# An audio tower with attention and experts: every product on 128 rows, and z in f16 halves

## What was changed

z is held three times: in fp32, and as an f16 high and low half. VectorE makes fp32, high and low of groups 0 and 2, ScalarE the high half and the fp32 of group 1, whose low half VectorE subtracts. `M` and `proj` become f16 halves too, made by ScalarE and GpSimd during the last steps of the convolutions. A product with z is then three f16 products in place of one in fp32. The ones, the bias rows, and the low halves of the weights' second parts get 128 rows, the bias rows with zeros beyond rows 0 and 32; the low halves' rows 64 to 127 now repeat the same weights, against the low half in rows 64 to 127 of `y_rest` and `mixed_turned_rest`. In the output projection that product moves behind the wait for the low halves. The load of ScalarE's table for Exp moves from ahead of the values' squares and copies to behind them.

```diff
@@ -1094,13 +1098,17 @@
                 if n == STEPS + 1:
 
                     act.wait_ge(qkv_made, 1)
-                    nc.scalar.activation(M[:, 0:D], join_q, ACT.Copy)
+                    nc.scalar.activation(M[:, 0:D], join_q, ACT.Copy).then_inc(qkv_kept, 1)
+                    nc.scalar.activation(MH[:, 0:D], join_q, ACT.Copy).then_inc(qkv_high, 1)
                     act.wait_ge(qkv_made, 2)
                     nc.scalar.activation(bias[:, 0:D], join_bias_q, ACT.Copy).then_inc(bias_rounded, 1)
                     act.wait_ge(qkv_made, 3)
                     nc.scalar.activation(bias[:, D:3 * D], join_bias_kv, ACT.Copy).then_inc(bias_rounded, 1)
                     act.wait_ge(qkv_made, 4)
-                    nc.scalar.activation(M[:, D:3 * D], join_kv, ACT.Copy)
+                    nc.scalar.activation(M[:, D:3 * D], join_kv, ACT.Copy).then_inc(qkv_kept, 1)
+                    nc.scalar.activation(MH[:, D:3 * D], join_kv, ACT.Copy).then_inc(qkv_high, 1)
+                    act.wait_ge(join_in, 16 * JOIN_LOADS)
+                    nc.scalar.activation(JH[:], wt["proj"][:], ACT.Copy).then_inc(proj_high, 1)
 
         second = slice(TAPS[1], TAPS[1] + TAPS[2])
 
...
@@ -1159,9 +1167,14 @@
             for n in sorted(SPLIT_STEPS):
                 for k in SPLIT_STEPS[n]:
                     _, hi, lo = splits[k]
-                    p = lo.shape[0]
                     pool.wait_ge(split_high, k + 1)
-                    nc.gpsimd.tensor_tensor(lo[:], raw[k][0:p], hi[0:p], ALU.subtract)
+                    nc.gpsimd.tensor_tensor(lo[:], raw[k][:], hi[:], ALU.subtract)
+            pool.wait_ge(qkv_kept, 2)
+            pool.wait_ge(qkv_high, 2)
+            nc.gpsimd.tensor_tensor(ML[:], M[:], MH[:], ALU.subtract)
+            pool.wait_ge(join_in, 16 * JOIN_LOADS)
+            pool.wait_ge(proj_high, 1)
+            nc.gpsimd.tensor_tensor(JL[:], wt["proj"][:], JH[:], ALU.subtract)
 
 
 
...
@@ -1173,7 +1186,8 @@
 GPOS = POS_PAD // GROUPS
 TOK = BATCH * GPOS
 NTOK = GROUPS * TOK
-BROWS = 33
+BROWS = 128
+LOW_ROW = 32
 HEADS, HD = 12, 16
 SLOT = 32
 CHUNK = 128 // SLOT
...
@@ -1198,6 +1212,7 @@
 VV_FAR = 60000.0
 
 FINAL_BANKS = (1, 2, 0)
+Z_HIGH = (("z_v", 2), ("z_a", 1), ("z_v", 4))
 KEPT = (4, 5)
 MIX_BANKS = (2, 0, 1)
 P0_BANKS = (0, 1)
...
@@ -1237,6 +1252,8 @@
         TA = sb("normed_tokens", [TOK, GROUPS, 128])
         h6 = sb("h6", [128, NTOK])
         z = sb("z", [128, NTOK])
+        ZH = sb("z_high", [128, NTOK], f16)
+        ZL = sb("z_low", [128, NTOK], f16)
         h0 = sb("resid", [TOK, GROUPS, D])
         r2 = sb("attn_scale", [TOK, 4])
         no_bias = sb("no_bias", [TOK, 1])
...
@@ -1354,27 +1371,34 @@
                 nc.tensor.transpose(B[FINAL_BANKS[g]][:, 0:TOK], TA[:, g, :], ident[:]).then_inc(S["fl_e"], 1)
 
 
+            def times_z(g, o, tokens, high, low, begins=True):
+
+                pe.wait_ge(S[Z_HIGH[g][0]], Z_HIGH[g][1])
+                nc.tensor.matmul(o, ZH[:, tokens], high, start=begins, stop=False)
+                nc.tensor.matmul(o, ZH[:, tokens], low, start=False, stop=False)
+                pe.wait_ge(S["z_low"], g + 1)
+                nc.tensor.matmul(o, ZL[:, tokens], high, start=False, stop=False)
+
             def keys_or_values(banks, cols):
                 for g in range(GROUPS):
-                    pe.wait_ge(S["z"], g + 1)
                     o = pair(banks, g)
-                    nc.tensor.matmul(o, z[:, g_cols(g)], M[:, cols], start=True, stop=False)
+                    times_z(g, o, g_cols(g), MH[:, cols], ML[:, cols])
                     nc.tensor.matmul(o, ones[:], bias[:, cols], start=False, stop=True).then_inc(S["qkv"], 1)
 
             keys_or_values((3, 2), slice(2 * D, 3 * D))
             for g in range(GROUPS):
                 o = pair(KEPT, g)
-                nc.tensor.matmul(o, z[:, g_cols(g)], wt["proj"][:], start=True, stop=False)
+                times_z(g, o, g_cols(g), JH[:], JL[:])
                 nc.tensor.matmul(o, ones[:], bias[:, 3 * D:4 * D], start=False, stop=True).then_inc(S["pj"], 1)
             keys_or_values((0, 1), slice(D, 2 * D))
             for g in range(GROUPS):
                 o = pair((6, 7), g)[0:GPOS, :]
-                nc.tensor.matmul(o, z[:, g * TOK:g * TOK + GPOS], M[:, 0:D], start=True, stop=False)
+                times_z(g, o, slice(g * TOK, g * TOK + GPOS), MH[:, 0:D], ML[:, 0:D])
                 nc.tensor.matmul(o, ones[:, 0:GPOS], bias[:, 0:D], start=False, stop=True).then_inc(S["qkv"], 1)
 
             def again(g):
 
-                nc.tensor.matmul(pair(KEPT, g), z[:, g_cols(g)], wt["proj"][:], start=(g != 1), stop=False)
+                times_z(g, pair(KEPT, g), g_cols(g), JH[:], JL[:], begins=(g != 1))
                 nc.tensor.matmul(pair(KEPT, g), ones[:], bias[:, 3 * D:4 * D], start=False, stop=False)
                 nc.tensor.matmul(pair(KEPT, g), ones[:], bias[:, 4 * D:5 * D], start=False, stop=False)
 
...
@@ -1477,8 +1501,8 @@
                 pe.wait_ge(S["ot_s"], 2 * (g + 1))
                 nc.tensor.matmul(o, XH[:, c], wt["woah"][:], start=False, stop=False)
                 nc.tensor.matmul(o, XH[:, c], wt["woal"][:], start=False, stop=False)
-                nc.tensor.matmul(o, XS[0:D2, c], wt["wobl"][:], start=False, stop=False)
                 pe.wait_ge(S["ot_l"], 2 * (g + 1))
+                nc.tensor.matmul(o, XS[:, c], wt["wobl"][:], start=False, stop=False)
                 nc.tensor.matmul(o, XL[:, c], wt["woah"][:], start=False, stop=False)
                 nc.tensor.matmul(o, XS[:, c], wt["wobh"][:], start=False, stop=(g != 0)).then_inc(S["op"], 1)
 
...
@@ -1521,7 +1545,7 @@
                     nc.tensor.matmul(o, wt[w + "ah"][:, e, :], YL[:], start=False, stop=False)
                     nc.tensor.matmul(o, wt[w + "al"][:, e, :], YH[:], start=False, stop=False)
                     nc.tensor.matmul(o, wt[w + "bh"][:, e, :], YS[:], start=False, stop=False)
-                    nc.tensor.matmul(o, wt[w + "bl"][:, e, :], YS[0:D2, :], start=False, stop=True).then_inc(S[done], 1)
+                    nc.tensor.matmul(o, wt[w + "bl"][:, e, :], YS[:], start=False, stop=True).then_inc(S[done], 1)
 
             def expert_out(n):
                 e = EXPERT_ORDER[n]
...
@@ -1562,11 +1586,9 @@
 
             A(h6[:].rearrange("c (g b j) -> c b g j", g=GROUPS, b=BATCH),
               B[2][:, 0:NTOK].rearrange("c (b g j) -> c b g j", g=GROUPS, b=BATCH), ACT.Gelu, scale=gain_s[:, 6:7], bias=gains[:, 14:15]).then_inc(S["h6"], 1)
-            for g in range(GROUPS):
-                act.wait_ge(S["fl_e"], g + 1)
-                A(z[:, g_cols(g)], B[FINAL_BANKS[g]][:, 0:TOK], ACT.Identity, scale=gain_s[:, 7:8], bias=gains[:, 15:16]).then_inc(S["z"], 1)
-            act.wait_ge(S["tiny"], 1)
-            A(tiny[:, 1:2], tiny[:, 0:1], ACT.Exp)
+            act.wait_ge(S["fl_e"], 2)
+            for dst in (ZH, z):
+                A(dst[:, g_cols(1)], B[FINAL_BANKS[1]][:, 0:TOK], ACT.Identity, scale=gain_s[:, 7:8], bias=gains[:, 15:16]).then_inc(S["z_a"], 1)
 
 
             for bank, some in ((3, slice(0, 2)), (2, slice(2, 3))):
...
@@ -1574,6 +1596,8 @@
                 o = B[bank][:, 0:(some.stop - some.start) * D].rearrange("p (g c) -> p g c", c=D)
                 A(v2[:, some, :], o, ACT.Square).then_inc(S["square"], 1)
                 A(raw[:, some, :], o, ACT.Copy).then_inc(S["v_raw"], 1)
+            act.wait_ge(S["tiny"], 1)
+            A(tiny[:, 1:2], tiny[:, 0:1], ACT.Exp)
             act.wait_ge(S["r2"], 1)
             act.wait_ge(S["padded"], 3)
             for g in range(GROUPS):
...
@@ -1716,6 +1740,18 @@
                     .then_inc(S["fl_t"], 1)
 
 
+            made = 0
+            for g in (0, 2):
+                dve.wait_ge(S["fl_e"], g + 1)
+                v.tensor_scalar(z[:, g_cols(g)], B[FINAL_BANKS[g]][:, 0:TOK], gain_s[:, 7:8], gains[:, 15:16], ALU.mult, ALU.add).then_inc(S["z_v"], 1)
+                dve.wait_ge(S["z_v"], made + 1)
+                v.tensor_copy(ZH[:, g_cols(g)], z[:, g_cols(g)]).then_inc(S["z_v"], 1)
+                made += 2
+                if g:
+                    dve.wait_ge(S["z_a"], 2)
+                    v.tensor_tensor(ZL[:, g_cols(1)], z[:, g_cols(1)], ZH[:, g_cols(1)], ALU.subtract).then_inc(S["z_low"], 1)
+                dve.wait_ge(S["z_v"], made)
+                v.tensor_tensor(ZL[:, g_cols(g)], z[:, g_cols(g)], ZH[:, g_cols(g)], ALU.subtract).then_inc(S["z_low"], 1)
             for n, some in enumerate((slice(0, 2), slice(2, 3))):
                 dve.wait_ge(S["square"], n + 1)
                 v.reduce_sum(n2[:, some.start * HEADS:some.stop * HEADS], v2[:, some, :].rearrange("p g (h d) -> p (g h) d", h=HEADS), AX.X)
...
@@ -1960,13 +1997,13 @@
         loads = [(wt[n][:], src[n]) for n in WEIGHTS]
         splits = []
         for n, shape in SPLIT.items():
-            for part, rows in (("a", 128), ("b", D2))[:1 if n == "w2" else 2]:
```

(30 more changed lines are left out.)

## What the kernel has to compute

```python
# after the 7 convolutions
norm_h = _fp32_layernorm(h, fln_g, fln_b)          # [tokens, 128]
h = norm_h @ proj_w + proj_b                       # [tokens, 192]
# attention on the normed h; 12 heads of 16
qkv = layernorm(h) @ w_qkv.T
vn = v / max(norm(v), 1e-6)
# position 0: softmax(q k^T * scale) v; other positions: softmax(vn vn^T * scale) v
h = h + out @ w_proj.T + b_proj
# experts on the normed h
w, idx = gate(x2)                                  # sigmoid, 2 of 4 groups, 2 of 8 experts
h1 = einsum('td,eid->tei', x2, w1); h3 = einsum('td,eid->tei', x2, w3)
y = einsum('tei,edi,te->td', silu(h1) * h3, w2, cw)
h = h + y + silu(x2 @ sw1.T) * (x2 @ sw3.T) @ sw2.T
```

## Where the time went without the edit

| | before |
|---|---|
| time, median of 3 | 272.88 us |
| profiled execution: its time / span of its slowest core (core 5) | 273.42 / 271.6 us |
| spans of the 8 cores | 267.1 to 271.6 us |
| mean granted TensorE clock of the 8 cores | 0.948 to 0.975 |
| TensorE, VectorE, ScalarE, GpSimd busy | 91%, 79%, 56%, 50% of the span |
| VectorE, ScalarE, GpSimd busy from 250 to 260 us | 8.73, 1.64, 3.65 of 10 us |
| TensorE busy from 250 to 260 us | 10.00 of 10 us |
| share of the chain that ended last: output products L1542, hidden products L1524, L1520 | 4.9%, 4.5%, 3.9% |

### Its profile

How to read it: one execution, slowest core, us unless ns; L and a number is a source line. 1 busy time by engine, 2 the same in 40 slices (tenths; PEclk the granted TensorE clock), 3 DMA queues, 4 the chain that set the end, 5 groups by cost and what they waited for, 6 DMA issues and landing times. The chain is left out here.

```text
span 271.6 us, 7038 instructions; the slowest of 8 cores (267.1 to 271.6 us)
## 1 busy us (share of the span) xinstructions
PE 246.5 (91%) x2646; PEld 181.8 (67%) x2646; DVE 213.6 (79%) x728; ACT 152.3 (56%) x286; POOL 135.7 (50%) x158
## 2 busy tenths in 40 slices
PE   7899988899899999999979987998999887889993
PEld 2436866896899989899969976554445655435552
DVE  2686869999898898899848998876576787769966
ACT  2145369289758949868995553844023977152120
POOL 1515149548949858886895653758510400002510
PEclk9675899999999999999999999999999995799999
DMA  4600023012014003101600000000000000000001
GB/s 108 161 18 2 14 64 90 14 58 96 4 51 128 2 26 99 33 6 49 187 0 4 4 2 0 2 1 0 2 0 0 4 0 5 0 2 0 2 0 45
DMA packets 7455, 8.72 MB, mean 32 GB/s; under 512 B 1904, under 2 KB 6108, under 8 KB 7420
## 3 DMA queue, kind: packets, MB, share of 16 engines
q1 hardware_dynamic: 7226, 8.11, 10.6%
q10 hardware_dynamic: 194, 0.16, 0.3%
HBM read 6.61 MB, written 0.29 MB: 25 GB/s over the span
## 5 line engine op out<-in xcount | busy, mean ns | idle before, releaser
L415 POOL TENSOR_TENSOR act<-gelu,act 128x512 f16<-128x512 f32 (+2 forms) x91 | 96.1, 1063 | 51.4 <-ACT act L379 40.1
L580 PE MATMUL Y<-conv_w_high,act 128*128 128x128 f16 x1104 | 105.5, 221 | 5.2 <-POOL act L415 4.8
L580 PE MATMUL Y<-conv_w_low,act 128*128 128x128 f16 x552 | 97.6, 221 | 0.0
L580 PEld LDWEIGHTS Y<-conv_w_high,act 128*128 128x128 f16 x1104 | 88.8, 99 | 9.4 <-POOL act L415 6.8
L1047 ACT ACTIVATE gelu<-E,ident_and_gains,gain_scaled 128x512 f32<-128x512 f32 (+2 forms) x91 | 68.5, 758 | 47.3 <-PE E L622 30.1
L580 PEld LDWEIGHTS Y<-conv_w_low,act 128*128 128x128 f16 x552 | 54.7, 99 | 4.2 <-issue 0.9
L379 ACT ACTIVATE act<-gelu 128x512 f16<-128x512 f32 (+2 forms) x81 | 48.8, 610 | 0.7 <-POOL act L407 0.6
L834 DVE BATCH_NORM_STATS2 stats<-Y 128x6 f32<-128x256 f32 x96 | 36.4, 419 | 7.5 <-PE Y L580 7.1
L850 DVE TENSOR_TENSOR scaled<-Y,rsqrt_g 128x512 f32<-128x512 f32 (+3 forms) x49 | 30.6, 658 | 0.8
L602 PE MATMUL E<-ident_and_gains,scaled 128*128 128x128 f32 x186 | 28.7, 276 | 2.4 <-DVE scaled L850 2.2
L602 PEld LDWEIGHTS E<-ident_and_gains,scaled 128*128 128x128 f32 x186 | 20.6, 141 | 6.9 <-DVE scaled L850 4.7
(11 more groups left out here) (366 smaller groups left out, 429.4 us busy)
## 6 DMA issues: line engine op xcount, KB each, us to landing
windows_stacked<-windows_high_low SPq DMA_DIRECT2D x33, 40.0 KB
raw<-in_w SPq DMA_DIRECT2D x6, 192.0 KB, 2.7
raw<-in_w SPq DMA_DIRECT2D x12, 96.0 KB, 2.7
windows<-in_x SPq DMA_DIRECT2D x22, 40.0 KB
raw<-in_w SPq DMA_DIRECT2D x3, 288.0 KB, 3.5
conv_w<-in_wconv SPq DMA_DIRECT2D x1, 640.0 KB, 5.7
conv_w<-in_wconv SPq DMA_DIRECT2D x2, 192.0 KB, 4.2
w_qkv<-in_wqkv SPq DMA_DIRECT2D x1, 288.0 KB
```

The source lines that it names most:

```text
L415: ins = ops.tensor_tensor(act_cols(layer, 1, col, cols, s), gelu_place(u, n)[:, c:c + cols], act_cols(layer, 0, col, cols, s), ALU.subtract)
L580: last = nc.tensor.matmul(Y[YPAIR[g]][:, n, :], src[:, part, c:c + 255:2], wt_part[:, w + tap, :], start=(k == 0), stop=(k == 3 * taps - 1))
```

## Timing with the edit

Run time went down by 0.67%.

The changed kernel takes 272.4 us (median of 21 runs, 270.52 to 272.97), the kernel before, run beside it, 274.44 us (median of 21, 271.83 to 276.05). The ratio is 0.9933, 95% interval 0.991 to 0.9956: 0.7% faster, about 1.8 us. The forecast was 2.9 us, from 272.88 (three runs) to 270.0 us. A second measurement of the same kernel, on another occasion, gave 0.9979 (0.9936 to 1.0023), with a median of again 272.4 us.

The account below looks back on a forecast made before the run. TensorE was taken to bound the expert stage; around z, a chain through TensorE, VectorE's statistics and the evictions. Terms 2.2 + 0.4 + 0.5 = 3.1 us gave about 269.9 us; predicted 270.0 us, range 268.0 to 273.4.

Parts of the forecast that it names:

- Switches of the row count in the experts: Expert stage: 128 rows everywhere should save 3.5 us over the 18 five-product halves, of which 2.2 us was kept.
- the gate and the output projection: Gate and output projection: the same switch to 128 rows was to give 0.4 us.
- Products with z: Six groups up to the statistics: 2 us saved on TensorE, of which 0.5 us leaves the chain to the attention scale.
- The table load hides behind the wait for the scale: ScalarE's table load, moved later, was to hide behind the wait for the attention scale; no separate gain was given.
- The idle stretch behind q: TensorE, done with q by 208 us, idles some 3 us for the scale, and the clock falls to 0.50.
- the way to the other side: After q: turns of keys and values double, costing about 3 to 5 us; time 273 us, or 275.

## Afterwards

### Why the prediction was wrong in its size

The direction was right, and the gains that it summed are there in the stages. It summed 3.1 us and named 270.0 us; the measured gain is about 1.8 us (ratio 0.9933), and the time 272.4 us. Point by point:

- **Switches of the row count in the experts, forecast at 2.2 us, and 0.4 us more in the gate and the output projection.** Right in the mechanism, and close in size. A 64-row product between 128-row ones put 0.26 us on either side where 0.16 is the rule. With 128 rows everywhere the way from the first gate product to the last sum fell from 28.0 us (29.5 on the one core whose clock fell there) to 25.2 us, on every core, with and without the other half of the change. This fits the Trainium skill, TensorEngine Tiling (Array Packing), Key Properties, by which changing the tiling mode drains TensorE, if a product of 64 rows counts as such a change; no run here shows that. The forecast also held back 1.3 of the 3.5 us that it counted for the hidden products, because VectorE could not follow. That is seen too, at 0.8 us: TensorE now waits for VectorE three times in the expert stage, 0.35, 0.24 and 0.20 us, on every core, and never did before.
- **Products with z, forecast at 0.5 us.** The way to the attention scale fell from 7.8 to 7.1 us. But with only the row count changed and z left in fp32 it was 7.3 us, so the 128-row biases bring 0.5 us of it and the halves 0.2 us. With the idle stretch filled, the kernel with halves took 0.9883 of the time before and the one with fp32 0.9887, each within about 0.5% either way: the halves are worth nothing that these runs can measure.
- **The table load hides behind the wait for the scale.** It did, as far as the profile shows: it ran from 206.09 to 207.37 us, and ScalarE was idle from 207.58 until the scale let it go on at 209.99.
- **The idle stretch behind q.** This step failed. The prediction saw the stretch ("some 3 us"), what it could do to the clock and to the turns ("about 3 to 5 us"), but kept it as the way to the other side and out of the sum. It is there in every profile of the changed kernel: TensorE waits 2.98 us, the granted clock goes from 1.00 to 0.50, and the way from the scale to the first score product grows from 5.7 to between 7.1 and 8.5 us. Its price was set high: 3 to 5 us were named, and the turns lost 1.4 to 2.8 us, since on five of eight cores the clock fell only 1.4 to 1.8 us behind the end of the wait, with the turns of the keys already done at full clock. In another profile of the same kernel three cores lost 2.1 to 3.0 us more in the scores than the other five. It got no chance of its own; the band in which the time then fell, within 1% of the kernel before, had 0.42 against 0.47 for more than 1% faster.

The main cause of the small gain is thus that idle stretch. With it filled by 25 products that nobody reads, the clock stayed at 1.00 up to 220 us, the way from the scale to the scores was 5.7 us on all cores, and the kernel took 269.24 us where the changed kernel took 272.4. Its ratio to the kernel before, 0.9883 (0.9826 to 0.994), is a gain of about 3.2 us: without the idle stretch the summed 3.1 us were there. Nearly the same fill, 24 products, took the kernel with only the 128-row part from a ratio of 1.0036 to 0.9887. The Trainium skill, TensorE: Matmul & The Clock Gate, Why this matters for your kernels, warns of idle gaps between bursts of products; these traces agree, with stretches of 2.85 and 2.98 us behind which, or in which, all eight cores lost the clock.

The gain was in reach by the row count and a fill alone. It was not only the new f16 products that opened the stretch: with fp32 products and 128-row biases it was 2.85 us, against 0.59 us before.

What stays open: why the low clock lasts until the end of the turns on some cores and through the whole score stage on others, and what takes it down in the products with z and in the first experts when the halves go with 33-row biases and 64-row products (ratio 1.0201). In that kernel three cores lost the clock in the products with z, before any idle stretch behind q, so the idle stretch is not the only thing that takes it down. The moved table load and the moved product of the output projection were not run by themselves.

### What to carry to other kernels

A product of 64 rows between products of 128 rows cost more here than its columns (0.52 us for two distances where 0.32 us is the rule); giving it 128 rows, with zeros or with repeated weights that add a term, took this cost away. When a change makes TensorE finish early ahead of a wait that it doesn't shorten, the gain turns into an idle stretch; look at what runs behind it, and fill it in the same change, because the clock may fall just there and take back more than was won. Set a mechanism that the rows support into the sum and not only beside it.

### What the runs showed of the hardware

- The switch costs on both sides: 0.26 us into the 64-row product and 0.26 us out of it, where 0.16 us is the distance between 128-row products of the same 384 columns.
- The turns at 0.50 take nearly double: 36 f16 turns took 4.02 us against 2.18 on cores at 0.50 throughout (3.64 us where the clock came back before their end), nine fp32 turns of the keys 2.18 against 1.20, nine of q 1.14 against 0.72.
- The same kernel, in the same execution, has the low clock for very different lengths on its cores: with the 128-row part alone, core 0 was back at 1.00 by 215.5 us, and core 4 stayed at 0.50 from 212 to beyond 232 us, where it cost 4.7 us more in the score stage.
- Filling the stretch of about 3 us with 24 or 25 products of 256 columns kept the clock at 1.00 up to 220 us on all eight cores in each of three profiles.
- How long TensorE waited behind q went with how many cores lost the clock there: 0.59 us, none of eight; 1.34 us, two of the five that still had 1.00; 2.85 to 2.98 us, all eight in each of three profiles, from 0.6 us before the end of the wait to 2 us behind it.
